# Adding the attention's input on Pool from the third token group on, and a closing normalisation five blocks later

### Which function is being tuned?

```python
# x: (4, 1024, 128)
x = _layernorm(x + attention(x), axis=-1)          # out @ Wo.T + bo ends the attention
shared = (silu(xf @ shared_w1.T) * (xf @ shared_w2.T)) @ shared_w3.T
scores = sigmoid(xf @ router_w.T)
_, top_idx = top_k(scores + expert_bias, 2)
gates = scores * one_hot(top_idx, 8).sum(-2)
h1, h2 = split(einsum('td,ehd->teh', xf, w12))
routed = einsum('teh,edh->td', silu(h1) * h2 * gates[:, :, None], w3)
x = _layernorm(x + shared + routed, axis=-1)
```

### What does the change do?

For groups 2 to 7 the matmul with the identity that added the attention's input to the projection is left out. Pool adds the input and the fixed row into a new tile, x_c, behind its sixth gating of the group two before, and VectorE adds that tile in place of the fixed row. The closing normalisation of group G-2 (finish) moves from behind block 5 to behind block 10.

```diff
--- before.py
+++ after.py
@@ -195,6 +195,8 @@
         warm = sb("warm", [P, GT], F32)
 
         z = sb("z", [P, GT, D], F32)
+
+        x_c = sb("x_c", [P, GT, D], F32)
         stat1 = sb("stat1", [P, GT, 6], F32)
         mv1 = sb("mv1", [P, GT, 2], F32)
         var1 = sb("var1", [P, GT], F32)
@@ -270,6 +272,7 @@
         bvb_done = sem("bvb_done")
         c_full = sem("c_full")
         c_done = sem("c_done")
+        x_c_done = sem("x_c_done")
         r_split = sem("r_split")
         turned = [sem("turned_even"), sem("turned_odd")]
         y_full = sem("y_full")
@@ -522,6 +525,7 @@
 
             def project(G, u):
 
+
                 if u == 0:
                     for par in range(2):
                         pe.wait_ge(turned[par], (G // 2 + 1) * PAIRS // 2 * 16)
@@ -532,9 +536,10 @@
                 T = G * GT + u
                 o = projected[:, u * D:u * D + D]
                 for c in range(PAIRS):
-                    pe.matmul(o, attn_t[:, T // KT, c, T % KT * P:T % KT * P + P], wo[:, c, :],
-                              start=(c == 0), stop=False, skip_group_check=True)
-                mm = pe.matmul(o, ident[:], xtok[:, T, :], start=False, stop=True, skip_group_check=True)
+                    mm = pe.matmul(o, attn_t[:, T // KT, c, T % KT * P:T % KT * P + P], wo[:, c, :],
+                                   start=(c == 0), stop=(G > 1 and c == PAIRS - 1), skip_group_check=True)
+                if G < 2:
+                    mm = pe.matmul(o, ident[:], xtok[:, T, :], start=False, stop=True, skip_group_check=True)
                 if u == GT - 1:
                     mm.then_inc(y_full, 1)
 
@@ -774,8 +779,11 @@
             def sums_and_moments(G):
 
                 dve.wait_ge(y_full, G + 1)
-                dve.tensor_tensor(z[:], projected.rearrange("p (t d) -> p t d", t=GT),
-                                  crow[:].unsqueeze(1).to_broadcast([P, GT, D]), ALU.add).then_inc(z_done, 1)
+                rest = crow[:].unsqueeze(1).to_broadcast([P, GT, D]) if G < 2 else x_c[:]
+                if G > 1:
+                    dve.wait_ge(x_c_done, G - 1)
+                dve.tensor_tensor(z[:], projected.rearrange("p (t d) -> p t d", t=GT), rest,
+                                  ALU.add).then_inc(z_done, 1)
                 dve.wait_ge(z_done, G + 1)
                 for u in range(GT):
                     ins = dve.bn_stats(stat1[:, u, :], z[:, u, :])
@@ -923,7 +931,7 @@
                             if G * ROUTE_STEPS + step:
                                 dve.wait_ge(rt, G * ROUTE_STEPS + step)
                             route(step).then_inc(rt, 1)
-                    if c == 5 and G > 1:
+                    if c == 10 and G > 1:
                         finish(G % 2, G - 1, 0, GT)
                     if G < NG - 1:
                         if G and c == 4:
@@ -1130,6 +1138,12 @@
                 pool.tensor_tensor(rstd2[:, first:end], var2[:, first:end], power[:, first:end],
                                    ALU.pow).then_inc(rstd2_done, 1)
 
+            def add_fixed_row(G):
+                pool.wait_ge(c_done, 1)
+                pool.wait_ge(z_done, G)
+                pool.tensor_tensor(x_c[:], xtok[:, G * GT:(G + 1) * GT, :],
+                                   crow[:].unsqueeze(1).to_broadcast([P, GT, D]), ALU.add).then_inc(x_c_done, 1)
+
             scale(NB * NH - 2, 0)
             rsqrt1(0)
             scale(NB * NH - 1, 1)
@@ -1145,6 +1159,8 @@
                     pool.wait_ge(hid_done, G * NBLK + NSH + e + 1)
                     at = hid[G % 2][NSH + e]
                     pool.tensor_tensor(at, at, gate_b[:, e, :], ALU.mult).then_inc(gated, 1)
+                    if e == 5 and G + 2 < NG:
+                        add_fixed_row(G + 2)
             rsqrt2(NG - 1, 0, GT)
             rsqrt2(NG, 0, GT - 1)
             rsqrt2(NG + 1, GT - 1, GT)
```

### What did one profiled run look like?

How to read it: one execution, slowest core, us unless ns; L and a number is a source line. 1 busy time by engine, 2 the same in 40 slices (tenths; PEclk the granted TensorE clock), 3 DMA queues, 4 the chain that set the end, 5 groups by cost and what they waited for, 6 DMA issues and landing times.

```text
span 906.9 us, 20700 instructions
## 1 busy us (share of the span) xinstructions
PE 854.5 (94%) x7929; PEld 522.5 (58%) x8058; DVE 792.9 (87%) x1157; ACT 708.3 (78%) x1398; POOL 629.9 (69%) x399
## 2 busy tenths in 40 slices
PE   4879999999999999999999999999998999999996
PEld 1245555555555555555555555555555788888885
DVE  6969999999999999999999999999995777777874
ACT  2479999999999999999999999999997433333330
POOL 2588888888788888888778888888651454444445
PEclk9989999999999999999999999999999999999999
DMA  6154222333323222233333322233312223332223
GB/s 169 43 146 106 64 63 62 68 71 86 74 64 74 63 63 62 64 75 71 80 72 65 73 63 63 63 67 75 72 28 60 94 94 107 106 87 76 73 96 116
DMA packets 80228, 70.72 MB, mean 78 GB/s; under 512 B 53506, under 2 KB 57858, under 8 KB 80002
## 3 DMA queue, kind: packets, MB, share of 16 engines
q1 hardware_dynamic: 80130, 69.39, 31.0%
HBM read 22.86 MB, written 2.23 MB: 28 GB/s over the span
## 4 chain that ended last, share of the span: by engine, by line
ACT 41%; PE 36%; DVE 11%; issue 7%; POOL 3%; DMA 2%; SPq 1%; ACTq 0%; POOLq 0%; DVEq 0%
ACT prob L1007 31%; PE pE L570 7%; PE ring L448 7%; ACT qk_raw L964 7%; DVE nmax L749 6%; PE pO L476 5%; PE ring L637 4%; PE pE L637 4%; PE pE L672 3%; PE pO L672 3%; ACT o_sum L973 2%; PE ring L535 1%; DVE qk_aug L846 1%; DVE raw_w L846 1%; DMA qk_swap<-qk_raw 0%
## 5 line engine op out<-in xcount | busy, mean ns | idle before, releaser
L749 DVE TENSOR_REDUCE nmax<-ring 128x1 bf16<-128x1024 f32 x512 | 602.7, 1222 | 39.9 <-PE ring L448 26.9
L1007 ACT ACTIVATE prob<-pE 128x512 bf16<-128x512 f32 x1024 | 556.7, 620 | 23.5 <-PE pE L570 11.2
L570 PE MATMUL pE<-qk_aug 128*128 128x512 bf16 x957 | 340.5, 381 | 16.6 <-DMA qk_aug<-nmax_t 5.2
L448 PE MATMUL ring<-qk_aug 128*128 128x512 bf16 x962 | 297.5, 386 | 15.6 <-DMA qk_aug<-qk_rope 6.1
L476 PEld LDWEIGHTS pO<-vt,prob 128*128 128x128 bf16 x4096 | 201.2, 98 | 118.6 <-issue 1.1
L476 PE MATMUL pO<-vt,prob 128*128 128x65 bf16 x4096 | 229.1, 194 | 0.8 <-DVE o_sum L755 0.3
L448 PEld LDWEIGHTS ring<-qk_aug 128*128 128x128 bf16 x1024 | 93.6, 98 | 92.4 <-DVE nmax L749 32.7
L1068 POOL TENSOR_TENSOR qk_cos<-qk_raw,cos 128x1024 bf16<-128x1024 bf16 x62 | 131.5, 2122 | 21.1 <-DVE qk_rope L744 11.9
L570 PEld LDWEIGHTS pE<-qk_aug 128*128 128x128 bf16 x1024 | 94.8, 97 | 84.4 <-ACT prob L1007 61.6
L1072 POOL TENSOR_TENSOR qk_swap<-qk_swap,sin 128x1024 bf16<-128x1024 bf16 x62 | 131.6, 2123 | 15.0 <-DMA qk_swap<-qk_raw 15.0
L1079 POOL TENSOR_TENSOR qk_rope<-qk_cos,qk_swap 128x1024 bf16<-128x1024 bf16 x62 | 131.4, 2120 | 5.4 <-POOL qk_swap L1072 5.4
(11 more groups left out here) (155 smaller groups left out, 785.1 us busy)
## 6 DMA issues: line engine op xcount, KB each, us to landing
qk_swap<-qk_raw SPq DMA_DIRECT2D x128, 128.0 KB, 2.3
qk_aug<-qk_rope SPq DMA_DIRECT2D x128, 128.0 KB, 2.4
arena<-gates SPq DMA_DIRECT2D x64, 256.0 KB, 5.0
out_dram<-sum SPq DMA_DIRECT2D x7, 256.0 KB, 2.3
raw_w<-in_w_upT SPq DMA_DIRECT2D x4, 384.0 KB, 3.4
qk_aug<-nmax_t SPq DMA_DIRECT2D x64, 2.0 KB
xtok<-in_xtok SPq DMA_DIRECT2D x1, 1024.0 KB
nmax_t<-nmax SPq DMA_TRANSPOSE x63, 2.3
```

Source lines behind the costliest of these rows:

```text
L448: mm = pe.matmul(ring[:, r, half * 512:half * 512 + 512], q_aug[:, par, h, q * P:q * P + P], k_aug[:, par, h, half * 512:half * 512 + 512] ...
L570: pe.matmul(pE[:, at % SLOTS, :], k_aug[:, par, h, kt * P:kt * P + P], q_aug[:, par, h, qh * HALF:qh * HALF + HALF], start=True, stop=True ...
L749: dve.tensor_reduce(nmax[:, hp, q:q + 1], ring[:, r, :], AX.X, ALU.max, negate=True).then_inc(max_done, 1)
L1007: act.activation(prob[:, s % PBUF, :], pE[:, at % SLOTS, :], ACT.Exp, scale=SCALE).then_inc(e_done, 1)
```

### How long did it take before?

| | |
|---|---|
| time, median of 3 runs | 908.8 us (907.11 to 908.94) |
| profiled execution, its own time | 908.73 us |
| its span on the core | 906.9 us |
| PE busy | 854.5 us (94%) |
| DVE busy | 792.9 us (87%) |
| ACT busy | 708.3 us (78%) |
| POOL busy | 629.9 us (69%) |
| mean granted TensorE clock | 0.995 |

### Faster or slower?

New time over old: 1.0283, so slower.

The changed kernel takes 933.15 us (median of 5 runs, 932.29 to 934.39), against 907.73 us for the kernel before on the same chip: ratio 1.0283, 95% interval [1.0268, 1.0297]. It is slower by 25.4 us, and outside the forecast range.

A forecast was written before the change was run, and what follows sets the result against it. The prediction took TensorE to set the pace in the token groups' stage. It summed 908.8 + 7 (four iterations behind late gates) + 6 (delay at the end) - 1 (savings), or 921 us, range 914 to 927.

The forecast's parts named there:

- The gates start 6.7 us late, and the end is late by about 6 us: SyncE's order: first gating at about 793.8 instead of 787.07; all of the delay, about 6 us, stands after the last group.
- 1.7 us are lost in each of four iterations, 7 us in all: Iterations behind late gates: Pool's sum ready at 802.6, VectorE wanting it at 800.87, TensorE without slack; about 1.7 us each.
- Pool's addition is what VectorE waits for: Behind late gates, Pool's six gatings at 1.26 us and its addition, about as long, make the sum late for VectorE.
- At most 1.4 us are won from the 24 matmuls: TensorE in the group stage: 24 identity matmuls of about 0.06 us go, saving at most 1.4 us.
- The reverse case: Late gates fit into slack in the middle, the tail hides most of the delay, only savings show: 907.5 us; no separate chance.

### Why the forecast had the sign right and the size wrong

**The main cause.** The closing normalisation stands behind block 10 in place of block 5. With it put back, and Pool's addition kept, the kernel took 908.73 us against 907.46 (ratio 1.0011, [0.9998, 1.0023]); with it moved alone, in the kernel before, 924.61 against 907.38 us. In the changed kernel it acts through SyncE's order: the finished group's store waits for the normalisation and the gates wait behind the store, so that Pool's first gating comes 7.6 to 9.6 us after the start of block 10's product where it came 0.3 to 1.0 us after it.

**"The gates start 6.7 us late, and the end is late by about 6 us": right.** The first late gates came 6.80 us later, measured from the gating ahead, and that stays until the end, where TensorE waits for Pool's last gating as before (0.73 us where it was 0.25).

**"1.7 us are lost in each of four iterations, 7 us in all": the step that failed.** The four cost 6.06, 3.80, 4.60 and 5.17 us, 19.6 together. The mechanism forecast was Pool's sum of input and fixed row (x_c) too late for VectorE's sum, and TensorE without slack behind it. Both were seen, but the term left out what lengthens such a wait and what follows it.

- The clock. TensorE stood still for 2.5 to 4.3 us in each of these iterations, and matmuls behind ran at a granted clock of 0.50. From the resumption in block 7 to the transposition of x1 in block 8 it took 5.3, 5.3, 5.3 and 6.4 us where 3.7 to 3.8 had been enough before, 7.4 us in all, and this stretch leads to the next gates. With 20 unread matmuls put into each wait the clock stayed at 1.00, the stretch took 3.8 us and the kernel 927.15 us, 5.7 us less of a loss; in its trace the transfer of these gates was 2.1 us shorter too, so the 5.7 us need not be the clock's alone. The Trainium skill, "TensorE: Matmul & The Clock Gate", section "HAM oscillation — how this bites in real kernels", says that a wait between bursts of matmuls lets the clock be throttled again and that the next burst then starts cold; this trace agrees, with 0.50 behind the wait of 4.32 us. Not each wait did it: in the kernel that issued the late gates ahead of the store's data, one of 2.40 us was followed by a clock of 1.00.
- The transfer of the gates. From their issue to the first gating it took 5.25 to 7.22 us where it had taken 4.56 to 4.86 before, 5.1 us more over the four groups. The forecast named the store right ahead of the gates as something that may make it longer, and put it at nothing. With the gates issued ahead of the store's data, and just as late, the kernel took 930.05 us, 3.1 us less; the intervals meet, and in that trace the slow stretches took 2.8 us less as well, so the store's part is not shown. The gates of groups 3 and 5 stayed slow there, which is unexplained.
- The rest, 19.6 - 7.4 - 5.1 = 7.1 us, is as large as the forecast's whole term, but that is luck: with the normalisation late and no x_c to wait for, the same four distances still grew by 7.0 us, 3.0 of them in the transfer of the gates and none at a lower clock, which leaves 4.0 us without x_c. These three terms are read from one trace; the runs bear out that the first costs time, and leave the second uncertain.

**"Pool's addition is what VectorE waits for": only partly.** x_c kept VectorE idle for 0.95, 2.18, 0.96 and 0.96 us. Without it, with the normalisation late, the kernel still lost 17.2 us. In that trace the late gatings run beside VectorE's routing steps, and three of those with two input tiles took 1.2 to 1.3 us in each iteration, where they take 0.19 alone (before, it was one); VectorE came late to its sum without waiting for a semaphore. That these steps are what made it late is read from the trace; no run tested it. The forecast had not looked at what Pool's gatings would then run beside. The Trainium skill, "SBUF — State Buffer", section "Who interferes with whom", says that an operation of VectorE with two inputs in that memory contends with an operation of GpSimd that reads it, and that the pair of ports they share is an exclusive lock. The trace of the changed kernel agrees: the product of two tiles took 1.21 us beside a gating, the reduction of one tile 0.19 us.

**"At most 1.4 us are won from the 24 matmuls": not seen.** With the normalisation put back the kernel gained nothing. From one store of a finished group to the next it then took 25.10 to 25.46 us, over four iterations, against 25.14 to 25.16 before. In both kernels VectorE goes to its sum without idle time and block 5's product stands behind it, so TensorE's shorter blocks ahead of it only lengthen its wait there. That is read from the traces; no run tested it.

**The reverse case**, that slack would take up the late gates, did not happen: the delay grew in each of the four iterations.

**Gates first is no cure by itself.** With the gates ahead of the store the kernel took 927.70 us: x_c was on time, but the normalisation behind block 10 now ran beside Pool's gatings and took 4.95 us in place of 1.11. With the normalisation behind block 9 as well, ahead of the gatings, it took 907.68 us against 907.38 ([0.9984, 1.0012]). So the place behind block 10 costs in either order, by two different ways.

### What carries over to other kernels?

Before an operation is moved later, follow its result through every queue that takes it in program order: here a store that nobody waited for held back the gates that everybody waited for. Then ask what the moved operation, and all that it delays, will run beside: Pool's gatings stretched VectorE's operations on two tiles from 0.19 to 1.2 us, with no semaphore between them. And a new wait of TensorE on a loop can cost more than its length: here the matmuls behind such waits ran at the lower clock for 3 us and more.

### What did the runs show of the hardware?

- Waits of TensorE of 1.82 us and more were followed by matmuls at a granted clock of 0.50 (a matmul of 512 columns then started every 0.43 us where it had been 0.23), but not each of them. In the kernel with the gates first, one wait of 1.82 us was followed by 0.50 and another by 1.00; in the kernel with the late normalisation alone, waits of 1.14 to 1.97 us in block 7 were all followed by 1.00. The length of the wait alone did not decide it.
- Beside Pool's gatings of 1.25 us each, the four normalising operations of VectorE, 1.11 us together when alone, took 4.95 us: each took 1.27 to 1.32 us, about as long as one gating.
- The 16 KB of gates took 1.4 us from issue to the start of their spreading in the kernel before, 2.1 us in the changed kernel with the store of 256 KB right ahead, but 3.9 and 2.8 us for its groups 3 and 5. With the store's data behind them these two still took 2.9 and 3.1 us, and the others 1.4. That has no explanation here.
